# Adding the branch bias and the value bias with one 128-row matmul each, in place of two one-row matmuls, in a fused convolution, attention and mixture-of-experts kernel

**Profile.** The page is one execution under the profiler, slowest core; times in us unless marked ns, Lnnn a source line. Parts: engine busy times, 40 slices in busy tenths (PEclk is TensorE's granted clock), DMA queues, the critical chain, the costliest instruction groups (busy, mean ns, idle before and its releaser), DMA issues.

```text
span 130.7 us, 3395 instructions
## 1 busy us (share of the span) xinstructions
PE 114.0 (87%) x1154; PEld 85.0 (65%) x1154; DVE 98.8 (76%) x316; ACT 90.0 (69%) x202; POOL 61.8 (47%) x95
## 2 busy tenths in 40 slices
PE   5579899499997888998999999995996999999860
PEld 1378577387875445675777777774995687677630
DVE  0363968397599979998999999978778878777640
ACT  3146987466686699999779887875563957666612
POOL 6627599948939855752450787300033023311300
PEclk9999999999999999999999999999999999999997
DMA  3328999930000000000000011183000100000002
GB/s 90 90 67 245 320 338 335 290 74 0 5 0 0 0 0 5 0 0 3 5 0 0 26 62 41 46 222 90 0 8 0 58 27 0 0 5 0 0 5 80
DMA packets 11672, 8.30 MB, mean 63 GB/s; under 512 B 1060, under 2 KB 10504, under 8 KB 11656
## 3 DMA queue, kind: packets, MB, share of 16 engines
q1 hardware_dynamic: 11256, 7.53, 20.5%
q0 software_dynamic: 352, 0.54, 1.3%
q10 hardware_dynamic: 48, 0.02, 0.1%
HBM read 6.00 MB, written 2.08 MB: 62 GB/s over the span
## 4 chain that ended last, share of the span: by engine, by line
PE 55%; ACT 13%; DVE 13%; POOL 8%; issue 6%; DMA 2%; ACTq 0%; DVEq 0%; POOLq 0%
PE bank L1549 4%; ACT hidh L839 4%; PE bank L1598 4%; PE bank L1596 4%; PE bank L1603 4%; PE bank L1633 4%; PE bank L1635 3%; PE bank L1634 3%; ACT hid L842 3%; PE bank L1537 3%; PE bank L1561 3%; PE bank L1443 2%; POOL fg L654 2%; PE bank L1539 2%; PE bank L1538 2%
## 5 line engine op out<-in xcount | busy, mean ns | idle before, releaser
L839 ACT ACTIVATE hidh<-bank 128x512 f16<-128x512 f32 x32 | 19.6, 611 | 5.8 <-PE bank L1635 5.6
L646 POOL TENSOR_TENSOR hidl<-hid,hidh 128x512 f16<-128x512 f32 x7 | 8.1, 1155 | 31.5 <-ACT hid L799 31.5
L1598 PE MATMUL bank<-W2hl,hidh 128*128 128x128 f16 x128 | 17.7, 219 | 0.0
L1596 PE MATMUL bank<-W2hl,hidh 128*128 128x128 f16 x128 | 17.7, 219 | 0.0
L797 ACT ACTIVATE hidh<-bank 128x512 f16<-128x512 f32 x15 | 9.0, 597 | 12.7 <-PE bank L1539 12.5
L623 POOL TENSOR_TENSOR hidl<-hid,hidh 128x512 f16<-128x512 f32 x8 | 10.5, 1306 | 9.6 <-ACT hid L842 9.6
L1598 PEld LDWEIGHTS bank<-W2hl,hidh 128*128 128x128 f16 x128 | 12.5, 98 | 3.4
L1596 PEld LDWEIGHTS bank<-W2hl,hidh 128*128 128x128 f16 x128 | 12.5, 98 | 3.4
L1633 PE MATMUL bank<-zh,W1h 128*128 128x512 f16 x32 | 12.2, 380 | 1.2 <-ACT hid L842 1.1
L1537 PE MATMUL bank<-zg,W1h 128*128 128x128 f16 x60 | 11.0, 220 | 2.1 <-DVE zg L1190 1.7
L1603 PE MATMUL bank<-W2hl,hidl 128*128 128x128 f16 x128 | 12.4, 219 | 0.5 <-DVE hidl L1261 0.5
(11 more groups left out here) (261 smaller groups left out, 356.0 us busy)
## 6 DMA issues: line engine op xcount, KB each, us to landing
W1f<-in_L_ffn_W_dram SPq DMA_DIRECT2D x8, 256.0 KB, 5.8
W2f<-in_L_ffn_W_dram SPq DMA_DIRECT2D x8, 256.0 KB, 6.6
rows_dram<-zero_row SPq DMA_DIRECT2D x1, 990.0 KB, 10.6
xg<-rows_dram SPq DMA_DIRECT2D x5, 198.0 KB, 3.4
xT<-in_x_dram SPq DMA_DIRECT2D x2, 256.0 KB, 2.8
out_dram<-total SPq DMA_DIRECT2D x1, 256.0 KB, 2.1
out_dram<-total SPq DMA_DIRECT2D x2, 128.0 KB, 1.8
rows_dram<-rows,slot_at POOLq DMA_INDIRECT x8, 2.4
```

The lines of the kernel that those rows point to most:

```text
L839: act.activation(hidh[:, c, :], up_bank(n)[:, :], ACT.Silu, scale=1.0 / (XS * WS)).then_inc(high_ready, 1)
L1596: pe.matmul(o[:, t], hidh[:, c, t], W2hl[:, e, c, 0, :], start=(c == 0 and i == 0), stop=False, skip_group_check=True)
L1598: pe.matmul(o[:, t], hidh[:, c, t], W2hl[:, e, c, 1, :], start=False, stop=False, skip_group_check=True)
```

**Starting point.**

| what | value |
|---|---|
| median of 3 runs | 133.91 us (132.56 to 133.94) |
| profiled execution, its own time | 132.45 us |
| its span in the profile | 130.7 us |
| PE (TensorE matmul) busy | 114.0 us, 87% |
| PEld (weight load) busy | 85.0 us, 65% |
| DVE (VectorE) busy | 98.8 us, 76% |
| ACT (ScalarE) busy | 90.0 us, 69% |
| POOL (GpSimd) busy | 61.8 us, 47% |
| chain that ended last | PE 55%, ACT 13%, DVE 13%, POOL 8%, issue 6%, DMA 2% |

**Reference program.**

```python
# layer 0: attention over a convolution branch
f_x = relu(bn(conv1x1(x, wf, bf)));  g_x = relu(bn(conv1x1(x, wg, bg)))
h_x = conv1x1(x, wh, bh)
attn = softmax(einsum('bcn,bcm->bnm', f_x, g_x) * mid ** -0.5)
x = conv1x1(einsum('bnm,bcm->bcn', attn, h_x), wv, bv) + x
# layer 1: causal attention, softmax over the query axis
m = layernorm(tokens(x))
keys, queries, values = m @ Wk + bk, m @ Wq + bq, m @ Wv + bv
logits = where(triu(ones, k=1), -inf, queries @ keys^T)
t = tokens(x) + m + (softmax(logits, axis=1) / sqrt(128)) @ values
# mixture of 8 experts, the top two chosen, weights cw
n = layernorm(t)
out = t + n + sum_e cw[:, e] * (silu(n @ W1[e]) @ W2[e])
```

**Modification.** Four one-row float16 tiles become two tiles of 128 rows (`fold_bias`, `value_bias`): rows 32 to 63 each hold the low part of the bias, all other rows the high part. Two constant tiles, `two_ones` and `two_sixteens`, are zero but for rows 0 and 32. One matmul of 128 contracted rows then adds both parts. Since a step writes whole tiles or rows 32 to 63, the bias of the values is loaded broadcast over 128 partitions, and the folded bias is computed in all 128 rows of its PSUM bank. GpSimd makes the constants: two memsets of 128x128 and two of one row early, and two of one row in `slot_constants`. The declarations and the semaphore counts are left out here.

```diff
             sync.dma_start(bv_row[:, :], row(bv)).then_inc(bias_row_in, 16)
-            sync.dma_start(bvalue_row[:, :], row(bvalue)).then_inc(bias_row_in, 16)
+            sync.dma_start(bvalue_rows[:, :], row(bvalue).broadcast_to([P, P])).then_inc(bias_row_in, 16)
             sync.dma_start(bias_rows[0:1, :], row(bk)).then_inc(bias_in, 16)
...
             pool.memset(ones[:, :], 1.0).then_inc(ones_set, 1)
-            pool.memset(ones_h[:, :], 1.0).then_inc(ones_set, 1)
-            pool.memset(sixteen[:, :], XS).then_inc(sixteen_set, 1)
             pool.memset(identb[:, :], 0.0).then_inc(zero_set, 1)
             pool.memset(maskb[:, :], 0.0).then_inc(zero_set, 1)
-            pool.wait_ge(zero_set, 3)
+            pool.memset(two_ones[:, :], 0.0).then_inc(zero_set, 1)
+            pool.memset(two_sixteens[:, :], 0.0).then_inc(zero_set, 1)
+            pool.wait_ge(zero_set, 5)
+            for k in (0, LOW):
+                pool.memset(two_ones[k:k + 1, :], 1.0).then_inc(two_ones_set, 1)
+            pool.wait_ge(two_ones_set, 2)
             pool.affine_select(out=identb[:, :], in_=identb[:, :], compare_op=ALU.not_equal, fill=1.0,
...
+                for k in (0, LOW):
+                    pool.memset(two_sixteens[k:k + 1, :], XS).then_inc(two_sixteens_set, 1)
+                pool.wait_ge(two_sixteens_set, 2)
                 pool.memset(zero_row[:, :], 0.0).then_inc(zero_row_set, 1)
...
                 act.wait_ge(bias_row_in, 32)
-                act.activation(value_bias_h[:, :], bvalue_row[:, :], ACT.Copy,
+                act.activation(value_bias[:, :], bvalue_rows[:, :], ACT.Copy,
                                scale=WS).then_inc(value_bias_h_ready, 1)
...
                 dve.wait_ge(value_bias_h_ready, 1)
-                dve.scalar_tensor_tensor(out=value_bias_l[:, :], in0=bvalue_row[:, :], scalar=WS,
-                                         in1=value_bias_h[:, :], op0=ALU.mult,
+                low = slice(LOW, 2 * LOW)
+                dve.scalar_tensor_tensor(out=value_bias[low, :], in0=bvalue_rows[low, :], scalar=WS,
+                                         in1=value_bias[low, :], op0=ALU.mult,
                                          op1=ALU.subtract).then_inc(value_bias_l_ready, 1)
...
                 dve.tensor_scalar(foldh[:, :], pFOLD[:, 0:P], WS, None, ALU.mult).then_inc(foldh_ready, 1)
-                dve.tensor_scalar(fold_bias_h[:, :], pFOLD[0:1, P:2 * P], WS, None, ALU.mult).then_inc(fold_bias_ready, 1)
+                dve.tensor_scalar(fold_bias[:, :], pFOLD[:, P:2 * P], WS, None, ALU.mult).then_inc(fold_bias_ready, 1)
                 dve.wait_ge(foldh_ready, 1)
...
                 dve.wait_ge(fold_bias_ready, 1)
-                dve.scalar_tensor_tensor(out=fold_bias_l[:, :], in0=pFOLD[0:1, P:2 * P], scalar=WS,
-                                         in1=fold_bias_h[:, :], op0=ALU.mult,
+                low = slice(LOW, 2 * LOW)
+                dve.scalar_tensor_tensor(out=fold_bias[low, :], in0=pFOLD[low, P:2 * P], scalar=WS,
+                                         in1=fold_bias[low, :], op0=ALU.mult,
                                          op1=ALU.subtract).then_inc(fold_bias_ready, 1)
...
                 pe.wait_ge(bias_row_in, 32)
-                pe.matmul(pFOLD[0:1, P:2 * P], bias_cols[0:MID, 2:3], wvT[:, :], start=True, stop=False)
-                pe.matmul(pFOLD[0:1, P:2 * P], ones[0:1, 0:1], bv_row[:, :], start=False,
+                pe.matmul(pFOLD[:, P:2 * P], bias_cols[0:MID, 2:3].broadcast_to([MID, P]), wvT[:, :], start=True,
+                          stop=False)
+                pe.matmul(pFOLD[:, P:2 * P], ones[0:1, :], bv_row[:, :], start=False,
                           stop=True).then_inc(fold_done, 1)
...
                 pe.wait_ge(fold_bias_ready, 2)
-                pe.wait_ge(ones_set, 2)
+                pe.wait_ge(two_ones_set, 2)
                 pe.wait_ge(xl_ready, h + 1)
...
                     split_product(o, xh[:, b, t], xl[:, b, t], foldh[:, :], foldl[:, :], last=False)
-                    pe.matmul(o, ones_h[:, :], fold_bias_h[:, :], start=False, stop=False)
-                    last = pe.matmul(o, ones_h[:, :], fold_bias_l[:, :], start=False, stop=True)
+                    last = pe.matmul(o, two_ones[:, :], fold_bias[:, :], start=False, stop=True)
                 last.then_inc(hv_done, 1)
...
                 pe.wait_ge(value_bias_l_ready, 1)
-                pe.wait_ge(sixteen_set, 1)
+                pe.wait_ge(two_sixteens_set, 2)
                 for a in range(A):
...
                                   awh[:, 2 * P:3 * P], awl[:, 2 * P:3 * P], last=False)
-                    pe.matmul(pV[b][:, t], sixteen[:, :], value_bias_h[:, :], start=False, stop=False)
-                    last = pe.matmul(pV[b][:, t], sixteen[:, :], value_bias_l[:, :], start=False, stop=True)
+                    last = pe.matmul(pV[b][:, t], two_sixteens[:, :], value_bias[:, :], start=False, stop=True)
                 last.then_inc(v_done, 1)
```

More of the change, by code:

```diff
@@ L87, in conv_attention_moe_kernel @@
     HB = 4
+    LOW = 32
     POOL_WEIGHTS = 2
@@ L171, in conv_attention_moe_kernel @@
         bv_row = sb("bv_row", [1, P])
[L172 to L178, removed]
+        bvalue_rows = sb("bvalue_rows", [P, P])
+        fold_bias = sb("fold_bias", [P, P], fp16)
+        value_bias = sb("value_bias", [P, P], fp16)
+        two_ones = sb("two_ones", [P, P], fp16)
+        two_sixteens = sb("two_sixteens", [P, P], fp16)
         foldh = sb("foldh", [P, P], fp16)
@@ L391, in conv_attention_moe_kernel @@
         value_bias_l_ready = sem("value_bias_l_ready")
-        sixteen_set = sem("sixteen_set")
+        two_ones_set = sem("two_ones_set")
+        two_sixteens_set = sem("two_sixteens_set")
         l_done = sem("l_done")
@@ L579, in slot_constants @@
                           allow_small_or_imprecise_dtypes=True).then_inc(token_set, 1)
-                pool.wait_ge(zero_set, 6)
+                pool.wait_ge(zero_set, 8)
                 pool.affine_select(out=identh[:, :], in_=identh[:, :], compare_op=ALU.not_equal, fill=1.0,
```

**Forecast.** TensorE was taken to set the pace in layer 1. Saving 2.0 us on value tiles, less 0.3 us for GpSimd and 0.5 us for busy VectorE, gave -1.2 us: 132.7 us, range 131.5 to 134.1 us.

**After the run.** New time over old: 1.0082, so slower.

The changed kernel takes 134.74 us (median of 36 runs, 133.35 to 135.59), the kernel before 133.68 us in the same comparison (132.25 to 135.61). The ratio is 1.0082 with a 95% interval of 1.0055 to 1.0110: slower by 0.8%, where 1.2 us less was forecast.

A forecast was written before the change was run, and what follows sets the result against it.

The forecast's parts named there:

- the branch's tiles: Layer 1, TensorE: the 8 branch tiles save as much as the value tiles, but off the path, ending before a 1.73 us wait.
- The saving per tile: Layer 1, values on TensorE: a tile takes some 0.23 us instead of 0.48, saving 0.25 us for each of 8 tiles.
- What arrives of it: Layer 1: of the 2.0 us saved on the tiles of values, not all arrives; 0.5 us is allowed for loss.
- busy neighbours: Layer 1: VectorE, idle at most 1.44 us waiting for TensorE and otherwise nearly full, takes back 0.5 us.
- the forecast's own rival: Layer 1: VectorE and ScalarE already limit, the gain vanishes, GpSimd's 0.3 us stays: 134.4 us; no separate chance given.
- The later start: Ahead of the first layernorm: GpSimd reaches rstd later and delays the path by some 0.3 us.
- GpSimd's two new memsets: GpSimd ahead of rstd: the memsets and the wait behind them, about 0.15 us each, delay the path some 0.3 us.
- VectorE's work on the folded bias: Folded bias ahead of the layernorm: its wider evictions cost next to nothing.
- the expert stage keeps its length: Expert stage, on ScalarE and TensorE: starts earlier by the 1.2 us gained and keeps its length.

**Why the prediction was wrong.**

**The main cause: TensorE's clock.** The prediction had it that the branch's tiles finish ahead of a wait anyway, so that their shortening is worth nothing and costs nothing. It costs. TensorE's last work ahead of the wait for the first layernorm ends 1.33 us earlier, and the wait itself ends 0.98 us later, so that TensorE idles 4.04 us in place of 1.73 us. In the profiled execution its granted clock fell from 1.00 to 0.50 (1.2 of 2.4 GHz) at about 24.8 us, in the idle time, and rose at about 31.6 us, when TensorE had been at work again for some 5 us. Transposes, mixes and the first keys ran at half pace: from the first transpose behind the layernorm (normT) to the first logits it took 6.57 us, and 4.35 us where the clock held, so 2.22 us were lost. With 12 matmuls that nobody reads put into the idle time, and nothing else altered, the clock held there and the kernel took 132.41 us, a ratio of 0.9957 to the kernel before in place of 1.0082: 1.25%, about 1.7 us, is what the clock costs the changed kernel at the median. Of 38 executions of the changed kernel none had a mean granted clock of 0.99 or more (the highest was 0.987); of the kernel before 12 of 29 had, and with the filling matmuls 7 of 13. Within the changed kernel, too, the time follows the clock: its eight executions at 0.987 took 133.35 to 133.80 us, its nine at 0.962 took 135.09 to 135.59 us. The Trainium skill, "TensorE: Matmul & The Clock Gate", section "Why this matters for your kernels", warns of idle gaps between bursts of matmuls that send the clock to half. The trace agrees in kind: behind 4.04 us of idle time it fell, behind 1.45 and 1.73 us it did not. The length of the idle time does not decide it alone: it also fell behind 2.14 us, with the branch put back to one-row matmuls, and at 15.7 us behind 0.98 us, in the kernel before with 6 filling matmuls. With the values alone put back to one-row matmuls, it fell 0.3 us after the same 4.04 us had ended.

**The saving per tile was right.** 0.25 us was forecast, and a tile of values went from 0.48 to 0.22 us between the starts around it. The lost time did sit at the two borders between a 128-row and a one-row matmul, 0.15 us from start to start in place of 0.06. The Trainium skill, "TensorEngine Tiling (Array Packing)", section "Key Properties", says that a change of the tiling mode drains TensorE. That one row beside 128 rows is such a change is a reading, which no run here tests; the rows show the price, about 0.09 us for each of the two borders, and 0.07 us for the second one-row matmul.

**What arrives of it was nearly right.** 2.0 us less 0.5 us for busy neighbours, 1.5 us, was forecast. At an even clock 1.31 us arrive: 0.45 us ahead of the first logits and 0.86 us from there to the last read. With the values alone put back to two matmuls this second stretch takes 12.80 us again, and the kernel 135.14 us (ratio 1.016). So the forecast's own rival, that ScalarE and VectorE let the gain vanish, is out; that its 134.4 us came nearest to the measured time is luck.

**The later start was under-sized.** The prediction gave GpSimd's two new memsets 0.3 us, and next to nothing to VectorE's work on the folded bias. The first normT starts 0.98 us later. Of that 0.50 us are the memsets: the next instruction starts at 18.98 us in place of 18.48, 0.25 us for each of the two writes of one row, with the wait behind them, where the memsets of whole tiles beside them start 0.15 us apart. With them moved among the first constants the first normT came 0.50 us earlier. Another 0.42 us come with VectorE's write of the low part of the folded bias, now to rows 32 to 63: with the branch put back the first normT came that much earlier (26.04 us in place of 26.46). VectorE's timeline in the changed kernel:

```profile
14.84 0.27 DVE L945 SCALAR_TENSOR_TENSOR foldl<-bank,foldh 128x128 f16<-128x128 f32 x1
15.15 0.28 DVE L949 SCALAR_TENSOR_TENSOR fold_bias<-bank,fold_bias 32x128 f16<-32x128 f32 x1
15.46 0.69 DVE L956 TENSOR_REDUCE nmax<-bank 128x2 f32<-128x512 f32 x1
16.18 0.42 DVE L929 CAST fg<-fg 96x512 f16<-96x512 f32 x1
```

and in the kernel with the branch put back, where that write goes to row 0 of another tile:

```profile
14.84 0.28 DVE L946 SCALAR_TENSOR_TENSOR foldl<-bank,foldh 128x128 f16<-128x128 f32 x1
15.04 0.27 DVE L949 SCALAR_TENSOR_TENSOR fold_bias_l<-bank,fold_bias 1x128 f16<-1x128 f32 x1
15.24 0.67 DVE L956 TENSOR_REDUCE nmax<-bank 128x2 f32<-128x512 f32 x1
15.84 0.40 DVE L930 CAST fg<-fg 96x512 f16<-96x512 f32 x1
```

There each instruction starts 0.07 or 0.08 us ahead of its predecessor's end; in the changed kernel three in a row wait for that end, and the last starts 16.18 - 15.84 = 0.34 us later. GpSimd's last instruction on the low parts of f and g waits for that last instruction and starts 0.37 us later (16.75 us in place of 16.38); it also lasts longer (1.67 us in place of 1.61), and from there GpSimd works with hardly a gap to the layernorm's rstd. The Trainium skill, "VectorE: DVE Perf Modes", section "Two Vector instructions with no wait between them", has a VectorE instruction held until the earlier ones have finished when an operand starts in another group of 32 partitions than the last one of that memory. The trace agrees for all three. The last 0.06 us of the 0.98 stay open. The x input lands 0.13 us later (3.71 us in place of 3.58), which also happens without the change (3.78 us in the kernel before with filling matmuls), but of that only 0.05 us are left on VectorE at 14.84 us.

**The sum of the two profiled executions.** The experts' first activation (hidh) starts at 47.92 in place of 45.36 us: +0.98 (start) - 0.45 - 0.86 (bias matmuls) + 2.22 (clock ahead of the logits) + 0.67 (a second fall of the clock at 45 to 49 us, 2.97 us in place of 2.30) = +2.56 us. Behind that the expert stage keeps its length nearly (span +2.7 us in all), as forecast. The second fall occurs in some executions and not in others: with 12 filling matmuls the profiled execution had it; with GpSimd's one-row memsets moved among its first constants, or the branch or the values put back, it had not. Whether the change makes it more frequent stays open. At the median the terms fit as well: -1.31 + 0.98 = -0.33 us at an even clock, where -1.2 us was forecast, and 1.7 us for the clock give about +1.4 us, where +1.06 us was measured.

**What the change is worth without its side effects.** With 10 filling matmuls, and with GpSimd's one-row memsets moved among its first constants, the changed kernel took 132.04 us, ratio 0.9939 (0.9904 to 0.9973). That is not all the change's: 6 filling matmuls in the kernel before gave 0.9974 (0.9934 to 1.0014). The split between idle time made by the shorter branch and by the later start was not measured apart; with the branch put back, which undoes the first and 0.42 of the 0.98 us of the second, the ratio was 0.9999 (0.9945 to 1.0053).

**What to carry to other kernels.**

Before you shorten TensorE's work ahead of a wait that another engine ends, add the idle time up: work saved off the path lengthens the gap, and a gap can cost more behind it, at half the clock, than was saved. Fill such a gap with matmuls that nothing reads, as was done here, or with useful work moved from elsewhere, which no run here tried, and look at the granted clock of the stretch behind it. When small operands move to other partitions (rows 32 to 63 here), look at the start-to-start times on the engine that writes them, not only at the instruction's own duration.

**What the hardware showed that was not expected.**

- 2.75 us of matmuls without a reader, in a gap of 4.04 us, made a kernel of 134.7 us faster by about 1.7 us.
- The clock fell behind 2.14 us of idle time (1.00 to 0.50 at 25.9 us) and not behind 1.45 or 1.73 us in other kernels, yet at 15.7 us behind 0.98 us in one; behind the 2.14 us it was low until 29.3 us, and from 24.8 to 31.6 us in the changed kernel's profiled execution, with 4.04 us of idle time. With the same 4.04 us, in the kernel with the values put back, it was low from 26.8 to 30.2 us only. So the same idle time does not always cost the same.
- One small VectorE write at partition 32 delayed itself and the next two instructions by 0.34 us together.
- Two memsets of one row each, at rows 0 and 32, with their wait took 0.50 us of GpSimd's time, where neighbouring memsets of whole 128x128 tiles start 0.15 us apart. Set early, four such writes start at 4.85 and 4.99 us (both row 0), 5.24 and 5.38 us (both row 32): 0.14 us apart in the same row, 0.25 us where the row changes.
